# First q and first v in quarters, three q in halves, first scores behind the second q

### What does this kernel compute?

```python
# x, ctx: (16, 64, 512) f32; Wq: 512x4096; Wk, Wv: 512x1024; Wo: 4096x512
xn = (x - mean(x)) / sqrt(var(x) + eps)
q, k, v = xn @ Wq, ctx @ Wk, ctx @ Wv            # split in heads of 128
q, k = q * cos + rotate_half(q) * sin, k * cos + rotate_half(k) * sin   # rope
s = where(mask == 0, q @ k.T / sqrt(128), -1e9)
y = x + (softmax(s) @ v) @ Wo
h = (y - mean(y)) / sqrt(var(y) + eps)
gate, up = split(h @ U1 @ V1 + b1)
out = y + silu(gate) * up @ U2 @ V2 + b2
```

### What was edited?

The first q and the first v arrive in four pieces of 256 KB instead of two of 512 KB; the second and third q stay in halves, and the fourth q, which came whole, comes in halves too. A quarter lies in device memory on its own, with rows of 2 KB; the halves of the second to fourth q are now cut out of the whole unit, with rows of 4 KB as before. The mask is sent for one unit later. TensorE multiplies the second q ahead of the first scores and the third q ahead of the first transposed probabilities. VectorE multiplies the second q by the tables ahead of masking the first scores, and on VectorE and ScalarE some of the later steps change places.

```diff
--- before.py
+++ after.py
@@ -42,22 +42,18 @@
 PROJECTIONS = [u for u in UNITS if u[0] != "o"]
 CHUNKS = 4
 
-BY_PIECES = 5
-PIECE = [1, *[2] * (BY_PIECES - 1)]
-SLICED = {"q": 3, "k": 1, "v": 1, "o": 0}
-
-
-
-BY_ROWS = [("q", _g) for _g in (5, 7)]
+BY_PIECES = 6
+PIECE = [1, 1, 1, 2, 2, 2]
+SLICED = {"q": 1, "k": 1, "v": 1, "o": 0}
+
+
+
+BY_ROWS = [("q", 5), ("q", 7)]
 SPLIT_UNITS = [u for u in UNITS if u[0] == "o" or u == ("v", 1) or u in BY_ROWS]
 NTH_SPLIT = {u: n for n, u in enumerate(SPLIT_UNITS)}
 PIECES = [(u, a) for u in SPLIT_UNITS for a in (0, 2)]
 NTH_PIECE = {piece: n for n, piece in enumerate(PIECES)}
 
-
-X_AFTER = 3
-
-TABLE_AFTER = 3
 WARM_START, WARM_RANK = 14, 1
 
 RAW, PARTS, OUTS = 8, 3, 4
@@ -71,7 +67,7 @@
 INNER, LAG = 3, 4
 
 UNSCALED = 3
-X_AT, MASK_AT = (0, 1), (3, 0)
+X_AT, MASK_AT = (0, 1), (4, 0)
 
 ROPES = [u for u in UNITS if u[0] in "qk"]
 NTH_ROPE = {u: n for n, u in enumerate(ROPES)}
@@ -255,7 +251,10 @@
                         sp.dma_start(mask_raw[:], t["mask"]).then_inc(mask_in, 16)
                     if (n, c) == X_AT:
                         sp.dma_start(x[:], t["x"]).then_inc(x_in, 16)
-                    piece = t["w" + u + "_pieces"][g, c // PIECE[n]]
+                    if g < SLICED[u]:
+                        piece = t["w" + u + "_pieces"][g, c // PIECE[n]]
+                    else:
+                        piece = t["w" + u][g - SLICED[u]][:, c:c + PIECE[n]]
                     sp.dma_start(raw[:, n, c:c + PIECE[n]], piece).then_inc(piece_in[n][c // PIECE[n]], 16)
             for n in range(BY_PIECES, len(UNITS)):
                 u, g = UNITS[n]
@@ -370,6 +369,10 @@
             def values(i):
                 act.wait_ge(*multiplied(("v", i)))
                 copy(v[:, i * E:(i + 1) * E], turn(("v", i))).then_inc(v_ok, 1)
+
+            def rank_means():
+                act.wait_ge(ucol_full, 1)
+                nc.scalar.activation(ucol[:], UB[:, 0:RANK], ACT.Copy, scale=1.0 / E).then_inc(ucol_ok, 1)
 
             def exp(g):
                 act.wait_ge(sm_max, g + 1)
@@ -414,12 +417,12 @@
             high(3)
             probs_by_keys(2)
             queries_by_rows(("q", 5))
-            high(4)
+            high(3)
+            heads_high(1)
             exp(3)
             exp(4)
-            heads_high(1)
             probs_by_keys(3)
-            high(2)
+            high(3)
             values(1)
             probs_by_keys(4)
             high(4)
@@ -436,9 +439,8 @@
             exp(7)
             high(2)
             probs_by_keys(7)
-            act.wait_ge(ucol_full, 1)
-            nc.scalar.activation(ucol[:], UB[:, 0:RANK], ACT.Copy, scale=1.0 / E).then_inc(ucol_ok, 1)
-            heads_high(len(SUMMED) - 1)
+            rank_means()
+            heads_high(4)
 
             table(ACT.Sqrt)
             for i, half in enumerate((TQ, TP)):
@@ -519,7 +521,7 @@
                     dve.wait_ge(turned, BY_ROWS.index(u) + 1)
                 else:
                     dve.wait_ge(*multiplied(u))
-                if r < 2:
+                if u[1] == 0:
                     dve.wait_ge(table_ok, n + 1)
                 if r >= 2:
                     dve.wait_ge(rot_ok, r - 1)
@@ -583,17 +585,17 @@
             inverse_deviation(0)
             dve.wait_ge(scale_ok, 1)
             nc.vector.tensor_scalar(xn[:], x[:], mv[:, 0:1], scale[:], ALU.subtract, ALU.mult).then_inc(xn_ok, 1)
+            widen_table()
             rows_low()
-            widen_table()
             context_low()
             rope_products(("k", 0))
             rope_products(("q", 0))
             rotate(("k", 0))
             rotate(("q", 0))
+            rope_products(("q", 1))
             masked(0)
+            rotate(("q", 1))
             normalise(0)
-            rope_products(("q", 1))
-            rotate(("q", 1))
             rope_products(("q", 2))
             rotate(("q", 2))
             rope_products(("q", 3))
@@ -604,22 +606,23 @@
             normalise(1)
             normalise(2)
             rope_products(("k", 1))
-            low(3)
+            low(2)
+            rotate(("k", 1))
+            low(1)
             rope_products(("q", 4))
             low(1)
-            rotate(("k", 1))
             rotate(("q", 4))
             rope_products(("q", 5))
+            rotate(("q", 5))
             low(2)
             masked(3)
             masked(4)
-            low(1)
+            heads_low(1)
             normalise(3)
             low(1)
             normalise(4)
-            heads_low(1)
             rope_products(("q", 6))
-            rotate(("q", 5))
+            low(1)
             rotate(("q", 6))
             low(4)
             masked(5)
@@ -740,14 +743,15 @@
                 if chunks[-1] == CHUNKS - 1:
                     ins.then_inc(output_ok if u[0] == "o" else projected_ok, 1)
 
-            def first_values():
+            def first_values(chunks=range(CHUNKS)):
 
                 u = ("v", 0)
-                for c in range(CHUNKS):
+                for c in chunks:
                     pe.wait_ge(*arrived(u, c))
                     ins = nc.tensor.matmul(turn(u), cf[:, c, :], raw[:, slot(u), c, :], start=c == 0,
                                            stop=c == CHUNKS - 1)
-                ins.then_inc(projected_ok, 1)
+                if chunks[-1] == CHUNKS - 1:
+                    ins.then_inc(projected_ok, 1)
 
             def by_rows(u, a):
                 if a == 0:
@@ -831,30 +835,32 @@
 
             pe.wait_ge(ones_ok, 1)
             busy(WARM_START, ZB)
-            project(("k", 0), range(X_AFTER))
+            def output_all(g):
+                for a in (0, 2):
+                    output(g, (a, a + 1))
+
+
+
+            project(("k", 0), range(3))
             pe.wait_ge(ident_ok, 1)
             pe.wait_ge(xn_ok, 1)
             for c in range(EC):
                 ins = nc.tensor.transpose(TQ[:, c * P:(c + 1) * P], xn[:, c * P:(c + 1) * P], ident[:])
             ins.then_inc(xT_full, 1)
-            project(("k", 0), range(X_AFTER, CHUNKS))
-            project(("q", 0), range(TABLE_AFTER))
+            project(("k", 0), range(3, CHUNKS))
+            project(("q", 0), range(3))
 
             pe.wait_ge(rope2_ok, 2)
             for i in range(3):
                 ins = nc.tensor.transpose(TP[:, i * P:(i + 1) * P], rope2[:, i].rearrange("p h q -> p (h q)"), ident[:])
             ins.then_inc(table_full, 1)
-            project(("q", 0), range(TABLE_AFTER, CHUNKS))
+            project(("q", 0), range(3, CHUNKS))
             first_values()
-            def output_all(g):
-                for a in (0, 2):
-                    output(g, (a, a + 1))
-
+            project(("q", 1))
 
             scores(SCORED[0])
-            project(("q", 1))
+            project(("q", 2))
             transpose_probs(0)
-            project(("q", 2))
             project(("q", 3))
 
             scores(SCORED[1])
@@ -880,8 +886,8 @@
 
             scores(SCORED[3])
             attend(2)
-            for a in (0, 2):
-                by_rows(("q", 7), a)
+            by_rows(("q", 7), 0)
+            by_rows(("q", 7), 2)
             output(2, (0, 1))
             turn_rows(("q", 7))
             transpose_probs(5)
@@ -989,8 +995,8 @@
     wq, wk, wv = (by_chunks(w, E) for w in (wq, wk, i["L0_xattn_Wv"]))
     n = (CH - 1) * P
     shared = {
-        "wq_pieces": pieces(wq[:SLICED["q"]], 2), "wk_pieces": pieces(wk[:SLICED["k"]], 1),
-        "wv_pieces": pieces(wv[:SLICED["v"]], 2),
+        "wq_pieces": pieces(wq[:SLICED["q"]], 1), "wk_pieces": pieces(wk[:SLICED["k"]], 1),
+        "wv_pieces": pieces(wv[:SLICED["v"]], 1),
         "wq": np.ascontiguousarray(wq[SLICED["q"]:]), "wk": np.ascontiguousarray(wk[SLICED["k"]:]),
         "wv": np.ascontiguousarray(wv[SLICED["v"]:]),
         "wo": np.ascontiguousarray(wo.reshape(NG, GH, D, E).transpose(0, 2, 1, 3)),
```

### What did one profiled run look like?

How to read it: one execution, slowest core, us unless ns; L and a number is a source line. 1 busy time by engine, 2 the same in 40 slices (tenths; PEclk the granted TensorE clock), 3 DMA queues, 4 the chain that set the end, 5 groups by cost and what they waited for, 6 DMA issues and landing times.

```text
span 103.2 us, 1966 instructions; the slowest of 8 cores (102.2 to 103.2 us)
## 1 busy us (share of the span) xinstructions
PE 96.9 (94%) x747; PEld 85.0 (82%) x747; DVE 74.7 (72%) x134; ACT 55.8 (54%) x135; POOL 9.4 (9%) x13
## 2 busy tenths in 40 slices
PE   5979799999999999999999999999999999899970
PEld 5969696499999999877998879878888789699950
DVE  0134337636375969998999999999999998678430
ACT  5006603242000599436899896998797470566510
POOL 4040000300000000000000000000900610004000
PEclk9999999999999999999999999999999999999999
DMA  2989999999999999999999999989992000000003
GB/s 55 245 240 269 317 309 332 351 387 324 336 343 336 324 346 346 336 336 336 343 343 349 356 340 330 330 256 334 295 313 88 0 0 0 0 0 6 0 0 102
DMA packets 5736, 24.92 MB, mean 241 GB/s; under 512 B 880, under 2 KB 1360, under 8 KB 3680
## 3 DMA queue, kind: packets, MB, share of 16 engines
q1 hardware_dynamic: 5552, 24.61, 72.9%
q10 hardware_dynamic: 144, 0.13, 0.4%
q0 software_dynamic: 32, 0.07, 0.2%
HBM read 24.54 MB, written 0.26 MB: 240 GB/s over the span
## 4 chain that ended last, share of the span: by engine, by line
PE 80%; DMA 8%; DVE 5%; SPq 2%; issue 1%; ACT 1%; DVEq 0%
PE QB L711 24%; DMA raw<-wq_pieces_d 8%; PE SB L787 8%; PE YB L734 7%; PE YB L735 6%; PE YB L738 6%; PE OB L815 4%; PE QB L734 4%; PE QB L735 4%; PE QB L738 4%; PE OB L934 2%; DVE t L470 2%; PE QB L949 2%; PE TP L797 2%; SPq L259 2%; PE SB L952 1%
## 5 line engine op out<-in xcount | busy, mean ns | idle before, releaser
L470 DVE TENSOR_TENSOR wl<-raw,wh 128x1024 fp32r<-128x1024 f32 x22 | 27.6, 1293 | 0.0
L315 ACT ACTIVATE wh<-raw 128x1024 fp32r<-128x1024 f32 x22 | 22.3, 1053 | 3.0 <-PE YB L738 1.4
L711 PE MATMUL QB<-xT,raw 128*128 128x128 f32 x192 | 22.9, 277 | 0.7 <-DMA raw<-wq_pieces_d 0.7
L711 PEld LDWEIGHTS QB<-xT,raw 128*128 128x128 f32 x192 | 22.0, 192 | 1.2 <-ACT xT L315 0.8
L380 ACT ACTIVATE probs<-sm,rmax 128x64 f32<-128x64 f32 x32 | 10.7, 339 | 1.9 <-DVE rmax L566 1.9
L734 PE MATMUL YB<-wh,oh 128*128 128x512 f32 x28 | 11.7, 419 | 0.0
L735 PE MATMUL YB<-wh,ol 128*128 128x512 f32 x28 | 11.1, 396 | 0.0
L315 ACT ACTIVATE oh<-OB 128x1024 fp32r<-128x1024 f32 (+1 forms) x5 | 4.3, 852 | 11.6 <-PE OB L815 11.6
L470 DVE TENSOR_TENSOR t<-QB,cos 128x512 f32<-128x512 f32 x9 | 6.2, 688 | 4.5 <-PE QB L711 3.9
L787 PEld LDWEIGHTS SB<-kT,qT 64*128 64x128 f32 x128 | 7.5, 187 | 2.1 <-issue 1.1
L738 PE MATMUL YB<-wl,oh 128*128 128x512 f32 x28 | 8.8, 396 | 0.0
(11 more groups left out here) (134 smaller groups left out, 155.6 us busy)
## 6 DMA issues: line engine op xcount, KB each, us to landing
raw<-wo_d SPq DMA_DIRECT2D x8, 1024.0 KB, 18.1
raw<-wq_d SPq DMA_DIRECT2D x5, 1024.0 KB, 22.2
raw<-wq_pieces_d SPq DMA_DIRECT2D x6, 512.0 KB, 13.2
raw<-v_d SPq DMA_DIRECT2D x1, 1376.0 KB, 15.5
raw<-wk_pieces_d SPq DMA_DIRECT2D x4, 256.0 KB, 5.8
raw<-wv_pieces_d SPq DMA_DIRECT2D x2, 512.0 KB, 11.5
raw<-wk_d SPq DMA_DIRECT2D x1, 1024.0 KB, 19.9
raw<-wv_d SPq DMA_DIRECT2D x1, 1024.0 KB, 21.3
```

The source lines that it names most:

```text
L315: return nc.scalar.activation(dst, src, ACT.Copy)
L470: return nc.vector.tensor_tensor(o, a, b, op)
L711: return nc.tensor.matmul(dst[:, n // 2, n % 2], raw[:, slot(u), c, n * P:(n + 1) * P], src[:, c, :], start=start, stop=c == CHUNKS - 1, s ...
```

### What were the times without the change?

| what | value |
|---|---|
| median of 3 runs | 105.76 us (105.5 to 106.28) |
| the profiled execution's own time | 105.26 us |
| its span, slowest core | 103.2 us |
| spans of the 8 cores | 102.2 to 103.2 us |
| PE busy | 96.9 us (94%) |
| DVE busy | 74.7 us (72%) |
| ACT busy | 55.8 us (54%) |
| DMA | 24.92 MB, mean 241 GB/s over the span |

### What was predicted before the run?

TensorE, without waits from about 25 to 88 us, was taken as the bound, so only the opening counts: scores ending at 24.5 instead of 24.74 us gave 105.76 - 0.2 = 105.6 us, range 104.9 to 106.4.

### Did it help?

Change in run time: +2.5%.

The changed kernel takes 108.95 us (median of 4 runs, 107.9 to 111.7) where the kernel before, timed beside it, takes 106.02 us (105.5 to 107.7): 1.0252 times as long, with a 95% interval of 1.0204 to 1.0300. It is slower, by 2.9 us in the medians and by 2.7 us at that ratio. The forecast was 105.6 us. Medians are over all runs; ratios leave out runs in which a die was disturbed.

The account below looks back on a forecast made before the run.

Parts of the forecast that it names:

- TensorE waits for nothing from 25 to 88 us, so only the end of second q and first scores counts.: Opening: any gain or loss reaches the end only through TensorE finishing second q and first scores, 24.74 us before.
- Quarters bring the values' end forward by about a microsecond, to 18.7 us.: First q and values: 0.65 us wait, 0.33 matmuls, 0.1 gap, 0.2 inside values; some 1.2 us removable, ending about 18.7.
- the 0.1 us behind the values: Gap from the values' end at 19.76 to the scores' start, counted in the some 1.2 us that quarters can remove.
- The second q starts at about 19.7 and the scores end at 24.5 us.: TensorE's opening: second q starts about 19.7, ends 23.4, scores end 24.5 us, 0.2 us earlier than 24.74.
- Its landing time: Second q's halves, issued near 7.1 and 7.8 us, median 13.2 us: landings estimated about 19.9 and 21.4; later mask, about 0.2.
- A gain of 0.2 us: Whole kernel: scores ending at 24.5 instead of 24.74 us take the time from 105.76 to 105.6 us.
- The strongest rival: 2 KB rows, 0.9 us, 106.4 us.: Quarters' 2 KB rows move slower: 2.1 MB cost 0.9 us more, second q starts at 20.6; no chance of its own given.
- The new order costs nothing.: Reordering on VectorE and ScalarE from 35 us on touches no wait of TensorE; counted as nothing.

Follow-up runs that it names:

- the one with the old order: The kernel before's order of work on every engine, with the changed kernel's transfers (quarters, cut halves, later mask): 113.02 us beside 111.94 for the kernel before.

### Why was the prediction wrong?

The main cause: the change cuts the halves of the second, third and fourth q out of a whole 1 MB unit, and so reads 4 KB rows that lie 8 KB apart. They arrive more slowly, and TensorE waits for the second q. From 13 to 25 us the DMA then moved 249 to 323 GB/s on the eight cores where it had moved 333 to 340, at the same busy share. With the rows 12 KB apart, in an array of their own, and all else as in the change, the rate was 329 to 338 GB/s and the kernel took 0.9968 times the kernel before (0.9910 to 1.0026); the unaltered change took 1.0156 times (1.0106 to 1.0206) on the same chip, and 1.0252 (1.0204 to 1.0300) when it was first timed. With the halves in blocks of their own it took 0.9964 (0.9927 to 1.0001) on one chip and 1.0017 (0.9952 to 1.0082) on another. That the spacing is to blame, and not the place of the array, is the simplest reading of these two repairs; no run separates the two. The time seems to need a second part as well: with the cut halves kept and only the first q and v put back from quarters to halves, the kernel took 1.0012 times the kernel before (0.9974 to 1.0051).

The Trainium skill, in "DMA: Bandwidth & Descriptors", section "Latency and other measured facts", tells of copies within device memory whose rows lie a large power of two apart: 207 GB/s at 512 KiB, 103 GB/s at 4 MiB, and 214 GB/s, the full rate, at 4 MiB with 4 KiB added; it says that aliasing of the memory's channels is an inference. The remedy agrees with the runs here: at a pitch of 8 KB, adding 4 KB went with 329 to 338 GB/s in place of 278 to 335. The size does not carry over: in those figures the loss shrinks with the pitch and is almost gone at 512 KiB, and here there is a loss at 8 KB. The measurement decides. The channels are not seen in any run here.

- *TensorE waits for nothing from 25 to 88 us, so only the end of second q and first scores counts.* True of the kernel before, and most of the loss can be read off there. From the later of these two ends to the end of the span, the eight cores took 78.2 to 78.5 us before and 78.3 to 78.7 with the rows 12 KB apart. With the change, second q and scores end at 26.52 us instead of 24.74 on the slowest core, 1.8 of the 2.7 us of span. But the statement does not carry over once the stream of weights is late: the rest then took 78.4 to 79.7 us. By 50 us the slowest core had received 1.0 MB less (14.4 against 15.5 MB, rounded), which at 341 GB/s is 3 us. ScalarE could start to split the second v at 50.83 us instead of 46.08, and TensorE waited another 0.69 us at 57.6 us.
- *Quarters bring the values' end forward by about a microsecond, to 18.7 us.* The direction was right and the size less than half: in the mean of the eight cores the values ended at 19.3 us with the change and at 18.9 to 19.1 in the three executions with repaired halves, against 19.4 before. On the slowest cores it was 19.48 against 19.76. The terms also add up to 18.6 and not 18.7, since the 0.1 us behind the values does not bring their end forward.
- *The second q starts at about 19.7 and the scores end at 24.5 us.* This is the step that failed. Its landing time was taken from the kernel before, where its halves had rows of 4 KB in one block, and was moved only by the mask. That the rows keep their length but now lie 8 KB apart in the source was not priced. In the changed kernel the second q started at 19.2 to 21.1 us, on core 6 its second half was taken up at 23.43, and the scores ended at 24.1 to 26.5 us. With the rows 12 KB apart they ended at 23.5 to 24.3 us, and with the halves in blocks of their own at 23.1 to 24.3 on one chip and 23.9 to 25.6 on another, against 23.8 to 24.8 before. A gain of 0.2 us, as forecast, lies inside the intervals of the repairs (ratios 0.9968, 0.9964 and 1.0017); none of them is clear of zero, so that gain is neither shown nor ruled out.
- *The strongest rival: 2 KB rows, 0.9 us, 106.4 us.* It had the right symptom, a slower stream and a late second q, and the wrong part. With the quarters kept and the halves repaired, 3.97 to 4.02 MB had come between 2 and 16 us in the mean of the eight cores, where the kernel before had 3.99, and no time was lost. With the change it was 3.80 MB, and 3.90 on the other chip.
- *The new order costs nothing.* Held as far as the runs go: with the transfers of before and the new order the kernel took 111.79 us beside 111.94, on a chip that then granted TensorE 0.91 to 0.95 of its clock; and at full clock the kernels with the new order and repaired halves lost nothing that can be told from zero.

What stays open: why the cut halves cost no time once the first q and v are back in halves. Over 13 to 25 us the mean rate of the eight cores is then no better than that of the changed kernel on the other chip (310 against 309 GB/s), and by 50 us both have received 15.2 MB since 2 us, where the kernel before has 15.5. The difference lies earlier. By 22 us, when the second q is needed, the kernel with its first units in halves had 5.88 MB, the changed kernel 5.67 and the kernel before 6.03, and two cores waited for the second q where in the changed kernel all eight waited for cut halves. This points to when a shortfall comes, and not its size alone, as what costs time. Why it comes later there no run shows, and these two kernels were not timed on the same chip. Why the change lost 2.5% when it was first timed and 1.6% on another chip is not shown either.

### What carries over to other kernels?

When a diff changes where a transfer reads from, compare the distance between its rows and not only their length: here the same 4 KB rows in the same number made a difference of 1.9%, by the two ratios, with 8 and with 12 KB from row to row. In the profile the sign was a DMA that stayed fully busy while its GB/s fell. Then look at when the shortfall comes: ahead of the unit that TensorE needs next it was paid at once here, and it can be paid again where a later stage lives on a lead of the stream, as on three of eight cores here (0.4 to 0.9 us).

### What did the hardware show that was not expected?

- 4 KB rows 8 KB apart in device memory, all eight cores reading at once: 249 to 323 GB/s for 12 us (278 to 335 on another chip), in single slices down to 192; 12 KB apart: 329 to 338 GB/s; in one block: 323 to 342 GB/s. The other half of each 8 KB was queued right behind, so the same memory was read in full within a few microseconds, and that did not help.
- Right after the slow stretch two slices of the slowest core reached 379 and 390 GB/s (one of the kernel before had 387), which did not make up for it: from 25 to 50 us that core moved 341 GB/s, the kernel before 339.
- Rows of 2 KB cost next to nothing beside rows of 4 KB in this opening: 259 to 277 GB/s from 2 to 13 us in the kernels with quarters and repaired halves (mean 272), 266 to 284 before (mean 277), and the same bytes by 16 us within 0.03 MB.
- In one set of timings a chip granted all its cores 0.91 to 0.95 of TensorE's clock in every run, and the kernel before took 111.94 us; a few minutes later the chip with the same number granted the full clock, and it took 105.51 us. At the lower clock the kernel with the cut halves and the first units in halves was 0.2 us below it and the one with the old order 1.1 us above it: a comparison at that clock says little of one at full clock.
